# Reading the merge stage's first chunk during attention, and moving the hops of the last softmax sums behind three chunks of loads

**Trace summary.** How to read it: one execution, slowest core, us unless ns; L and a number is a source line. 1 busy time by engine, 2 the same in 40 slices (tenths; PEclk the granted TensorE clock), 3 DMA queues, 4 the chain that set the end, 5 groups by cost and what they waited for, 6 DMA issues and landing times. The chain is left out here.

```text
span 3485.5 us, 54760 instructions
## 1 busy us (share of the span) xinstructions
PE 3392.8 (97%) x19236; PEld 1381.9 (40%) x19236; DVE 2485.0 (71%) x4051; ACT 2129.3 (61%) x2518; POOL 1637.6 (47%) x799
## 2 busy tenths in 40 slices
PE   6999998999999999999999999998989999899999
PEld 3444443333333333333333333324544444344444
DVE  8777776777777777777777777746754444577775
ACT  4344442677777777777777777665655555566665
POOL 0000001688787887888878888777721111000000
PEclk9999998999999999999999999999999999999999
DMA  6455444232332323323223233208954444565553
GB/s 215 157 174 181 171 152 122 75 93 62 89 90 67 94 68 89 86 66 92 74 83 91 63 90 79 66 27 308 344 218 193 181 191 194 239 273 226 217 217 120
DMA packets 216196, 491.35 MB, mean 141 GB/s; under 512 B 46211, under 2 KB 79619, under 8 KB 189195
## 3 DMA queue, kind: packets, MB, share of 16 engines
q1 hardware_dynamic: 202944, 438.51, 37.7%
q10 hardware_dynamic: 13056, 50.33, 3.6%
HBM read 251.77 MB, written 186.67 MB: 126 GB/s over the span
## 5 line engine op out<-in xcount | busy, mean ns | idle before, releaser
L922 DVE TENSOR_REDUCE p_half_max<-p_scores 128x1 f32<-128x512 f32 x2048 | 1286.7, 684 | 361.8 <-PE p_scores L1049 346.8
L888 POOL TENSOR_TENSOR p_pair_sum<-p_probT 128x1024 f32<-128x1024 f32 x512 | 1205.7, 2363 | 340.6 <-ACT p_probT L1016 340.4
L1016 ACT ACTIVATE p_probT<-p_scoresT 128x1024 f32<-128x1024 f32 x1024 | 1007.4, 1023 | 321.5 <-PE p_scoresT L1071 215.4
L1049 PE MATMUL p_scores<-p_kq 96*128 96x512 f16 x2048 | 699.7, 387 | 8.0 <-DMA p_kq<-p_hi_lo 7.8
L1068 PE MATMUL p_scoresT<-p_kq 106*128 106x512 f16 x2048 | 640.9, 379 | 7.0 <-ACT p_probT L1016 6.9
L1077 PE MATMUL p_acc<-p_probT,p_v 128*32 128x512 f32 x4112 | 506.7, 599 | 0.0
L1049 PEld LDWEIGHTS p_scores<-p_kq 96*128 96x128 f16 x2048 | 190.4, 97 | 580.8 <-DVE p_half_max L922 338.8
L1544 PE MATMUL p_acc<-p_hi,all_win 128*128 128x512 f16 x1024 | 389.7, 381 | 4.2 <-DVE p_lo L1480 4.2
L1544 PE MATMUL p_acc<-p_lo,all_win 128*128 128x512 f16 x1024 | 389.6, 380 | 0.0
L1493 DVE TENSOR_REDUCE p_high<-p_g 128x1 f32<-128x2048 f32 x64 | 146.3, 2286 | 235.4 <-ACT p_g L1527 235.4
L1527 ACT ACTIVATE p_g<-p_acc,p_b_in,p_alpha 128x512 f32<-128x512 f32 x256 | 193.8, 777 | 163.5 <-PE p_acc L1544 163.4
(11 more groups left out here) (201 smaller groups left out, 4250.8 us busy)
## 6 DMA issues: line engine op xcount, KB each, us to landing
h_s<-p_g SPq DMA_DIRECT2D x64, 1024.0 KB, 3.9
p_h<-h_s SPq DMA_DIRECT2D x64, 1024.0 KB, 8.5
p_kq<-p_hi_lo SPq DMA_DIRECT2D x384, 128.0 KB, 2.4
back_raw<-xnT_s SPq DMA_DIRECT2D x17, 1024.0 KB, 6.9
end_recip<-recip_s SPq DMA_DIRECT2D x65, 256.0 KB
p_x<-x SPq DMA_DIRECT2D x16, 1024.0 KB, 6.9
p_ctx<-ctxT SPq DMA_DIRECT2D x16, 1024.0 KB, 6.9
qT_s<-p_qo SPq DMA_DIRECT2D x16, 1024.0 KB, 4.5
```

The lines of the kernel that those rows point to most:

```text
L888: pool.tensor_tensor(pair_sum[:, p, j:j + 2, :], probT[:, p % 2, j:j + 2, 0, :], probT[:, p % 2, j:j + 2, 1, :], ALU.add).then_inc(s_pre, 2)
L922: dve.tensor_reduce(half_max[:, par, j * 4 + n // 2, n % 2:n % 2 + 1], scores[:, u % 3, :], axis=AX.X, op=ALU.max, negate=True).then_inc(s ...
L1016: act.activation(probT[:, p % 2, j, :, :], scoresT[:, j % 2, :, :], ACT.Exp).then_inc(s_exp, 1)
L1049: pe.matmul(scores[:, u % 3, :], kq[par][0:QK, 1, j, (blk % 2 * 4 + qt) * P:(blk % 2 * 4 + qt + 1) * P], kq[par][0:QK, 0, j, half * CH:(ha ...
```

**Timings so far.**

| what | before |
|---|---|
| median of 3 runs | 3485.7 us (3484.93 to 3485.92) |
| profiled execution, its own time | 3487.32 us |
| its span in the profile | 3485.5 us |
| mean granted TensorE clock | 0.985 |
| TensorE matmuls busy | 3392.8 us (97%) |
| VectorE busy | 2485.0 us (71%) |
| ScalarE busy | 2129.3 us (61%) |
| GpSimd busy | 1637.6 us (47%) |

**Computes.**

```python
x = x + attention(layernorm(x), ctx, ctx, Wq, bq, Wk, bk, Wv, bv, Wo, bo)   # softmax weights times values, then @ Wo + bo
x = x + ffn(layernorm(x), W_in, b_in, W_out, b_out)                         # 8-bit weights, 16-bit activations, exact gelu
```

**Change tried.** Attend's SyncE program, three blocks before its end, reads merge's first chunk (1 MB) into `raw`, after the last split of `raw` and the first stores of `oT_s`. Merge takes its first chunk's high and low halves from there, so that its own program begins with x's chunk 0 and the bias, then chunk 1, and chunk 2 of the weighted values without a wait for a free buffer. The spread of the last sums is issued after chunk 2's loads (before: after chunk 1's), the store of the reciprocals ahead of chunk 4's, their broadcast ahead of chunk 5's (before: both ahead of chunk 2's). VectorE makes the reciprocals after tile 8 (before: tile 1), and GpSimd normalises the last values after chunk 8 (before: chunk 6).

```diff
 # attend, SyncE
+                if blk == BLOCKS - 3:
+                    wait_apart(sync, s_split, PAIRS * 4)
+                    for o in range(2):
+                        wait_apart(sync, s_o[o], 2 * 16)
+                    sync.dma_start(raw.rearrange("p o (h c) -> p (o h) c", c=CH), oT_s[0:P, :, 0:CH]).then_inc(s_in, 16)
                 store_recips(blk)
...
 # merge
+        first = raw.rearrange("p o (h c) -> p (o h) c", c=CH)
...
             def load_oT(c):
-                sync.wait_ge(s_lo, c * G + G)
-                sync.sem_inc(s_mark, 1)
+                if c > 2:
+                    sync.wait_ge(s_lo, c * G + G)
+                    sync.sem_inc(s_mark, 1)
...
-            for half in range(2):
-                sync.dma_start(oT[:, 0, 2 * half:2 * half + 2, :], oT_s[0:P, 2 * half:2 * half + 2, 0:CH]).then_inc(s_first[half], 16)
-            sync.sem_inc(s_oT[0], 32)
             load_x(0)
             sync.dma_start(bias[:, :], bo).then_inc(s_k0, 16)
+            sync.sem_inc(s_oT[0], 32)
             last_sums_stored()
             load_oT(1)
             load_x(1)
+            load_oT(2)
+            load_x(2)
             last_sums_spread()
-            last_recips_stored()
-            last_recips_in()
-            for c in range(2, NCH):
+            for c in range(3, NCH):
+                if c == 4:
+                    last_recips_stored()
+                if c == 5:
+                    last_recips_in()
                 if c == 12:
                     last_oT_stored()
...
 # merge, GpSimd
-                pool.tensor_tensor(lo[:, c % 2, g, :], oT[:, c % 2, g, :], hi[:, c % 2, g, :], ALU.subtract).then_inc(s_lo, 1)
+                pool.tensor_tensor(lo[:, c % 2, g, :], first[:, g, :] if c == 0 else oT[:, c % 2, g, :], hi[:, c % 2, g, :], ALU.subtract).then_inc(s_lo, 1)
...
-                if c == 6:
+                if c == 8:
                     pool.wait_ge(end.s_rb, blocks * 16 + 32)
...
 # merge, VectorE
-                if n == 1:
+                if n == 2 * CT:
                     dve.wait_ge(end.s_ss, blocks * 16 + 16)
...
 # merge, ScalarE
-                act.activation(hi[:, c % 2, g, :], oT[:, c % 2, g, :], ACT.Copy).then_inc(s_hi, 1)
+                act.activation(hi[:, c % 2, g, :], first[:, g, :] if c == 0 else oT[:, c % 2, g, :], ACT.Copy).then_inc(s_hi, 1)
...
+            act.wait_ge(s_in, B * G * 32 + 16)
             for g in range(G):
-                act.wait_ge(s_first[g // 2], 16)
                 high_part(0, g)
```

More of the change, by code:

```diff
@@ L847, in _ @@
                 store_first_sums(blk)
-            sync.wait_ge(s_in, PAIRS * 32)
+            sync.wait_ge(s_in, PAIRS * 32 + 16)
             for o in range(2):
@@ L1135, in _, with merge @@
             sums(BLOCKS, 0, BLOCKS * 16 + 8)
-def merge(nc, s_mark, back, end, ident, x, bo, sums_s, recip_s, oT_s, wo_hi, wo_lo, wo_inv, o_inv, x1_s, xnT_s, xn_max):
+def merge(nc, s_mark, back, end, ident, raw, s_in, x, bo, sums_s, recip_s, oT_s, wo_hi, wo_lo, wo_inv, o_inv, x1_s, xnT_s, xn_max):
     with ExitStack() as ctx:
@@ L1159, in merge @@
         s_eps, s_var, s_std, s_rstd, s_shift = m.sem("eps"), m.sem("var"), m.sem("std"), m.sem("rstd"), m.sem("shift")
-        s_first = m.sems("first_oT_in", 2)
         s_st, s_high = m.sem("stats"), m.sem("high")
@@ L1796, in build @@
         back = Back(nc, until_expanded)
-        merge(nc, s_mark, back, end, ident, a["x"], a["bo"], sums_s, recip_s, oT_s, wo_hi, wo_lo, w_inv[:, 3:4], o_inv, x1_s, xnT_s, xn_max)
+        merge(nc, s_mark, back, end, ident, raw, s_in, a["x"], a["bo"], sums_s, recip_s, oT_s, wo_hi, wo_lo, w_inv[:, 3:4], o_inv, x1_s, xnT_s, xn_max)
         expand(nc, s_mark, s_pe0, s_top, back, ident, a["b_in"], win16, win_high, xnT_s, xn_max, h_s, h_max)
```

**After the run.** The edit hardly moved the run time (-0.18%).

| what | before | after |
|---|---|---|
| median | 3487.63 us (20 runs, 3484.93 to 3490.9) | 3480.88 us (20 runs, 3476.65 to 3484.83) |
| ratio, 95% interval | | 0.9982 [0.9975, 0.9988] |
| span of the profiled execution | 3485.5 us | 3479.6 us |

The ratio is 6.3 us of 3487.63 (4.2 to 8.7). The forecast was 9.6.

A forecast was written before the change was run, and what follows sets the result against it. The prediction took TensorE to bound merge, losing time only where a load comes late. Start 3.6 - 0.5 plus chunk 2's 6.5 made 9.6 us, nearly all kept: 3476.2 us, range 3472.5 to 3481.5.

The forecast's parts named there:

- the two places: Merge's start and chunk 2, where a late load costs TensorE time: 3.6 - 0.5 + 6.5 = 9.6 us.
- The start, 3.6 us less 0.5: Merge's start: ScalarE begins on entering the block, TensorE's start some 3.6 us sooner, half a microsecond allowed as lost.
- The half microsecond set aside for x and the bias: Merge's start: 0.5 us allowed as lost if x and the bias do not land that much earlier.
- Chunk 2, 6.5 us: Merge's chunk 2: load issued some 15 us earlier, so TensorE's halt and slow tile go, 3.6 + 2.9 us.
- The read in attention, nothing: Attention: the 1 MB read is in a block with no raw-row load of its own; counted as nothing.
- Of which I expect to keep nearly all: The whole sum: nearly all of the 9.6 us expected to remain, giving 3476.2 us.
- a smaller halt: Merge's chunk 4: its load, held behind tile 8's reciprocals, halts TensorE as chunk 2 did; accounts for the lower gains.

The follow-up runs named there:

- The first chunk alone: Against the kernel before: only chunk 0 read into the raw rows in attention, hops left ahead of chunk 2's loads; 3482.49 us, ratio 0.9993.
- the hops alone: Against the kernel before: only the hops moved behind three chunks of loads, merge still loading chunk 0 itself; 3482.2 us, ratio 0.9993.

**Why the prediction was right in its mechanism and too large in its sum.**

The change made the kernel 6.3 us faster (ratio 0.9982, interval 0.9975 to 0.9988), because TensorE starts merge sooner and no longer halts for chunk 2. In the profile the two places gave the 9.6 us of the forecast, but 2.4 us are given back at chunk 5, whose weighted values come late because chunk 4's loads now wait for the reciprocals, and 1.5 us at another late load, of chunk 15, as the kernel before lost 2.2 us at one of chunk 12. A gain of over 0.2% had been given a chance of 0.74 and one within 0.2% only 0.23; the measured 0.18% is the less likely case, though the interval reaches 0.25%.

- **The start, 3.6 us less 0.5: right in sum, not in its parts.** The prediction had ScalarE begin as soon as it enters merge. It began 1.25 us after VectorE's first instruction of the stage (2356.48 against 2355.23), for the most part because SyncE raises the flag that it waits for only after issuing two loads, and TensorE's idle time fell by 2.6 us, from 6.86 to 4.26. The half microsecond set aside for x and the bias was not lost. Another half was gained that the sum did not have: before, VectorE stood 0.99 us for the spread sums after tile 1, and TensorE 0.49 us ahead of its first transposes because of it. That by the first transposes the gain is 3.1 us, as forecast, is luck. With the flag raised first, ScalarE and TensorE started 0.7 us sooner, of which 0.2 was left by the first transposes; the time, 3480.29 us, was not told apart.
- **Chunk 2, 6.5 us: the mechanism holds.** The load goes out 15.2 us sooner after the end of attention, ScalarE's wait of 3.96 us and TensorE's halt of 3.43 us are gone, and between the same transposes the profile is 6.5 us shorter. But 2.9 of it, the tile at a granted clock of 0.50, need not follow: with only the first chunk read early the halt was 3.30 us and the clock after it stayed at 1.00, so that the same late load cost 3.5.
- **The read in attention, nothing: right.** The 1 MB was counted as free, and from attention's first product of values and reciprocals to its last it took 1712.0 us before, 1712.2 after.
- **"Of which I expect to keep nearly all": this step failed.** Chunk 4's load, held behind the reciprocals, was named as what could make a smaller halt, as an edge of the range; it belonged in the sum, and it strikes at chunk 5. The hold leaves the DMA engines idle (share 0.02 for 3 us) and pushes chunk 4's 2 MB of loads into the stores and loads that follow (share 0.93 to 1.05 for 18 us). Chunk 5's weighted values, issued behind x's and so behind the store of an earlier sum, go out 12.8 us before ScalarE wants them and reach it after 15.6: ScalarE waits 2.81 us and TensorE loses 2.4. This wait, 2.5 to 2.8 us long, is in all three profiles that have the hold and load x first. It is in neither of two others with the hops moved: with the reciprocals one chunk later (3476.92 us, ratio 0.9977) those values went out 15.8 us before their use, with the weighted values issued ahead of x (3476.25 us, ratio 0.9974) 17.4. So hold and order make the halt together. In time neither is told apart from the change by its interval (0.9967 to 0.9987 and 0.9963 to 0.9984); what they are worth is read from merge, which takes 205.7 and 205.2 us in their profiles, with the change 209.6.
- **Two separate places: right, but not their sum in time.** That the halt at chunk 2 would grow by what the start gains did not happen: with only the first chunk read early the halt stayed at 3.30 us, because the hops moved forward with the start and chunk 2's load was issued 2.5 us sooner. The first chunk alone and the hops alone each gave 2.4 us by the ratio (0.9993); with intervals that include no gain at all (0.9984 to 1.0002 each) the times do not show whether the two add up to the 6.3 us of both.

The Trainium skill bears on two of these. "TensorE: Matmul & The Clock Gate" of the Trainium skill, Part 1 on the HAM clock gate, has the array at half rate when idle, released by activity, with a point that varies from run to run. The granted clock of 0.50 after the halt of 3.43 us agrees; the 1.00 after the halt of 3.30 us shows that a halt of nearly this length need not bring the slow rate. "DMA: Bandwidth & Descriptors" of the Trainium skill, "Queues, rings and completion order", says that each DMA engine consumes the descriptors of a ring in order; by that, weighted values issued behind x on SyncE's queue would also stand behind its 1 MB. No run here shows the rings: with the two exchanged ScalarE never waited, but there the values were issued 5.2 us sooner as well.

Open: how many executions have a late load in the later chunks (one at chunk 15 of the changed kernel's profile, one at chunk 12 of the kernel before's) is not known, as each kernel has one profile. The spread of the runs does not settle it: 8.2 us with the change and 3.3 us with the weighted values first would fit, but it is 12.6 us with the reciprocals one chunk later, whose profile has no late load. Also not settled is why the hops alone gained no more in time.

**What to carry to other kernels.**

When hops or loads are moved back in an in-order queue, look at what stands behind the new place: a wait there leaves the DMA engines idle now and full later, and the late load may show one chunk further on. In a queue in order, issue the load that is needed first, and do not put it behind another load's wait for a store. Count a halt of the matmul engine at its length, and the tile at the lower clock after it as a maybe.

**What the hardware showed that was not expected.**

Two halts of TensorE of nearly equal length, at the same place of two kernels, ended differently in the one execution of each that was profiled: after 3.43 us the granted clock was 0.50 (1.2 GHz) for six microseconds, after 3.30 us it was 1.00 (2.4 GHz). Loads of 512 KB of weighted values took 3.8 us to land at best, 7.9 in the median and 15.1 at worst in the changed kernel: there an issue 12.3 us ahead of the use was in time for chunk 14, and one 12.8 and 12.9 us ahead was late for chunks 5 and 15.
